# Cross-attention and experts: two attention operands of VectorE kept in PSUM, the biases folded

### Which function is being tuned?

```python
# attention: H = 16 heads of 8, projected to 64
Qr, Kr, Vr = (a.reshape(B, L, 16, 8) for a in (layernorm(x), ctx, ctx))
Q_, K_, V_ = Qr @ Wq + bq, Kr @ Wk + bk, Vr @ Wv + bv
scores = einsum('blhk,blgk->blhg', Q_, K_) / sqrt(64)
attn = softmax(scores, axis=-1)
x = x + einsum('blhg,blgv->blhv', attn, V_).reshape(B, L, 16 * 64) @ Wo + bo
# experts: 8, the best two of each token, 128 -> 512 -> 128
n = layernorm(x)
gate, index = top_k(softmax(n @ router_w), 2)
x = x + sum over the two of gate * (((n @ (wv * sv)) * gelu(n @ (w * s))) @ (w1 * s1))
```

### What was edited?

The queries stay in PSUM: the projection goes to bank 1 or bank 5 by turns, and qk reads it there; the ScalarE copy to q_sb is gone. The query bias is folded into the projection: the normalised x has 1 added to it (its 128 values then sum to 128), each weight gets the bias / 128, and the sum of the weights is taken off the bias. The key-bias term, till now column 8 of the projection and then a matmul against the identity, is now one matmul of xnT with that column of weights, broadcast, straight into the scores; so xnT is kept for four tiles. The sums z0 stay in PSUM, in columns 256 to 399 of the other parity's score bank, and are read there by the reciprocal and by z. The output projection moves from bank 5 to the second quarter of bank 4. Some declarations of tiles and semaphores are left out.

```diff
...
         xn = sb("xn", [P, 2, P])
-        xnT = sb("xnT", [P, 2, P])
-        q_sb = sb("q_sb", [P, 2, HD + 1, H])
+        xnT = sb("xnT", [P, G, P])
         qk = sb("qk", [P, 2, HD, H * H])
         neg_max = sb("neg_max", [P, 2, H])
         shifted = sb("shifted", [P, 2, H, H])
         sums_in = sb("sums_in", [P, 2, P + H, H])
         rowinv = sb("rowinv", [P, 2, H])
         pv, probs = sums_in[:, :, 0:P, :], sums_in[:, :, P:P + H, :]
-        z0 = sb("z0", [P, 2, P + H])
         z = sb("z", [P, 2, P])
...
                 return None
             return t, (AHEAD + j - lag) % 2
+
+        def quarter_of(j, lag):
+
+            return (AHEAD + j - lag) % G
+
+        def q_bank(b):
+
+            return bank[1 + 4 * b]
+
+        def z0_of(b):
+
+            return bank[3 - b][:, H * H:H * H + P + H]
...
                                              bias=shift[:, bass.ds(t, 1)]).then_inc(xn_ready, 1)
-                    if a := tile_at(g, j, -1):
-                        t, b = a
-                        act.wait_ge(q_psum, t + 1)
-                        if second_on(t):
-                            act.wait_ge(s_psum, t - 1)
-                        nc.scalar.copy(q_sb[:, b, :, :].rearrange("p i h -> p (i h)"), bank[1][:, 0:QW]).then_inc(q_ready, 1)
-
                     if a := tile_at(g, j, 1):
...
                         t, b = a
                         act.wait_ge(xnT_psum, t + 1)
-                        if second_on(t):
-                            act.wait_ge(q_psum, t - 1)
-                        nc.scalar.copy(xnT[:, b, :], bank[0][:, 0:P]).then_inc(xnT_ready, 1)
+                        if not isinstance(t, int) or t >= G:
+                            act.wait_ge(s_psum, t - (G - 1))
+                        nc.scalar.copy(xnT[:, quarter_of(j, -2), :], bank[0][:, 0:P]).then_inc(xnT_ready, 1)
                     if (a := group_at(g, j, PLACES)) and not last_group(a[0]):
...
                         t, b = a
                         act.wait_ge(o_psum, t + 1)
-                        nc.scalar.copy(x_sb[:, t, :], bank[5][:, 0:P]).then_inc(x2_ready, 1)
+                        nc.scalar.copy(x_sb[:, t, :], bank[4][:, P:2 * P]).then_inc(x2_ready, 1)
                     if (a := group_at(g, j, NORM)) and not (isinstance(g, int) and a == (NG - 2,)):
...
                 def value_turned():
-                    pe.wait_ge(setup_dve, 5)
-                    nc.tensor.transpose(bank[5][:, 0:P], o_projT[:, :], ident[:, :])
-                    nc.tensor.transpose(bank[5][0:HD, P:2 * P], out_biasT[:, :], ident[:, :]).then_inc(setup_pe, 1)
+                    pe.wait_ge(setup_dve, 4)
+                    nc.tensor.transpose(bank[7][:, 0:P], o_projT[:, :], ident[:, :])
+                    nc.tensor.transpose(bank[7][0:HD, P:2 * P], out_biasT[:, :], ident[:, :]).then_inc(setup_pe, 1)
                 def step(g, j):
                     if a := tile_at(g, j, -1):
                         t, b = a
                         pe.wait_ge(xnT_ready, t + 1)
-                        if first_on(t):
-                            pe.wait_ge(q_ready, t)
-                        else:
-                            pe.wait_ge(setup_dve, 4)
-                        nc.tensor.matmul(bank[1][:, 0:QW], xnT[:, b, :], q_proj[:, :, :].rearrange("p i h -> p (i h)"),
-                                         start=True, stop=False)
-                        nc.tensor.matmul(bank[1][:, 0:QW], ident[:, :], q_bias[:, :, :].rearrange("p i h -> p (i h)"),
-                                         start=False, stop=True).then_inc(q_psum, 1)
+                        if second_on(t):
+                            pe.wait_ge(qk_ready, t - 1)
+                        elif t == 0:
+                            pe.wait_ge(setup_dve, 3)
+                        nc.tensor.matmul(q_bank(b)[:, 0:P], xnT[:, quarter_of(j, -1), :],
+                                         q_proj[:, 0:HD, :].rearrange("p i h -> p (i h)"),
+                                         start=True, stop=True).then_inc(q_psum, 1)
                     if isinstance(g, int) and (g, j) == (-1, AHEAD):
...
                         if second_on(t):
                             pe.wait_ge(s_shifted, t - 1)
-                        nc.tensor.matmul(bank[2 + b][:, 0:H * H], ident[:, :],
-                                         q_sb[:, b, HD, :].unsqueeze(2).to_broadcast([P, H, H]), start=True, stop=False)
+                        nc.tensor.matmul(bank[2 + b][:, 0:H * H], xnT[:, quarter_of(j, 0), :],
+                                         q_proj[:, HD, :].unsqueeze(2).to_broadcast([P, H, H]), start=True, stop=False)
                         for i in range(HD):
...
                         pe.wait_ge(z_ready, t + 1)
                         if first_on(t):
-                            pe.wait_ge(zT_ready, t)
+                            pe.wait_ge(x2_ready, t)
                         nc.tensor.transpose(bank[4][:, 0:P], z[:, b, :], ident[:, :]).then_inc(zT_psum, 1)
                     if a := tile_at(g, j, 2):
                         t, b = a
                         pe.wait_ge(zT_ready, t + 1)
-                        if first_on(t):
-                            pe.wait_ge(x2_ready, t)
-                        nc.tensor.matmul(bank[5][:, 0:P], zT[:, b, :], o_proj[:, :], start=True, stop=False)
-                        nc.tensor.matmul(bank[5][:, 0:P], ones[0:HD + 1, :], out_bias[:, :], start=False, stop=False)
-                        nc.tensor.matmul(bank[5][:, 0:P], ident[:, :], x_sb[:, t, :], start=False, stop=True).then_inc(o_psum, 1)
+                        o = bank[4][:, P:2 * P]
+                        nc.tensor.matmul(o, zT[:, b, :], o_proj[:, :], start=True, stop=False)
+                        nc.tensor.matmul(o, ones[0:HD + 1, :], out_bias[:, :], start=False, stop=False)
+                        nc.tensor.matmul(o, ident[:, :], x_sb[:, t, :], start=False, stop=True).then_inc(o_psum, 1)
                     if a := group_at(g, j, NORM):
...
                         if second_on(t):
                             pe.wait_ge(hid_ready, t - 1)
+                        elif t == 1:
+                            pe.wait_ge(x2_ready, NT)
                         for psum, weights, ready in ((bank[1 + c % 2], g_tile, gate_psum), (bank[3 + c % 2], v_tile, val_psum)):
...
                         if second_on(t):
                             pe.wait_ge(yo_ready, t - 1)
-                        elif t == 0:
-                            pe.wait_ge(x2_ready, NT)
-                        else:
+                        elif t == 1:
                             pe.wait_ge(xn2T_ready, NG + 1)
...
                     dve.wait_ge(ln1_rstd, g + 1)
                     dve.wait_ge(ln1_mv, g * G + G)
-                    v.scalar_tensor_tensor(shift[:, at], mv[:, at, 0], -1.0, rstd[:, at], ALU.mult, ALU.mult).then_inc(ln1_shift, 1)
+                    v.scalar_tensor_tensor(shift[:, at], mv[:, at, 0], -1.0, rstd[:, at], ALU.mult, ALU.mult).then_inc(ln1_centre, 1)
+                    dve.wait_ge(ln1_centre, g + 1)
+                    v.tensor_scalar(shift[:, at], shift[:, at], 1.0, None, ALU.add).then_inc(ln1_shift, 1)
                 statistics(0)
                 dve.wait_ge(setup_pe, 1)
                 small(v.tensor_copy(qT_rep[:, :, :], bank[0][0:DK, 0:HD].unsqueeze(1).to_broadcast([DK, H, HD])))
-                small(v.tensor_copy(bq_rep[:, :], bank[0][0:DK, HD:HD + 1].to_broadcast([DK, P])))
+                small(v.tensor_reduce(wq_sum[:, :], bank[0][0:DK, 0:HD], AX_X, ALU.add))
+                small(v.tensor_scalar(bq_rep[:, :], bank[0][0:DK, HD:HD + 1].to_broadcast([DK, P]), wq_sum[:, 0:1], None,
+                                      ALU.subtract))
                 v.tensor_copy(kT[:, :], bank[0][0:DK, 16:17 + HD]).then_inc(setup_dve, 1)
...
                     dve.wait_ge(setup_pe, 4)
-                    v.tensor_copy(out_bias[0:HD, :], bank[5][0:HD, P:2 * P])
-                    v.tensor_copy(o_proj[:, :], bank[5][:, 0:P])
+                    v.tensor_copy(out_bias[0:HD, :], bank[7][0:HD, P:2 * P])
+                    v.tensor_copy(o_proj[:, :], bank[7][:, 0:P])
                     v.tensor_copy(sv_col[:, :], bank[6][:, 0:E * FC]).then_inc(sv_ready, 1)
...
                             t, b = out_of
                             dve.wait_ge(pv_ready, t + 1)
-                            v.tensor_reduce(z0[:, b, :], sums_in[:, b, :, :], AX_X, ALU.add).then_inc(z0_ready, 1)
+                            v.tensor_reduce(z0_of(b), sums_in[:, b, :, :], AX_X, ALU.add).then_inc(z0_ready, 1)
                         if stats_of:
...
                             t, b = out_of
                             dve.wait_ge(z0_ready, t + 1)
-                            v.reciprocal(rowinv[:, b, :], z0[:, b, P:P + H]).then_inc(inv_ready, 1)
+                            v.reciprocal(rowinv[:, b, :], z0_of(b)[:, P:P + H]).then_inc(inv_ready, 1)
                         if stats_of:
...
```

(17 more changed lines are left out.)

### What did one profiled run look like?

One profiled execution on the slowest core, in us unless ns is written; L12 is line 12 of the kernel. 1 busy time (PEld: TensorE's weight loads), 2 busy tenths in 40 slices (PEclk: granted clock), 3 DMA queues, 4 the chain that ended last, 5 costly groups with the idle time before them and its releaser, 6 DMA issues.

```text
span 327.7 us, 6044 instructions
## 1 busy us (share of the span) xinstructions
PE 263.0 (80%) x1619; PEld 233.1 (71%) x1620; DVE 236.3 (72%) x463; ACT 117.7 (36%) x297; POOL 182.4 (56%) x138
## 2 busy tenths in 40 slices
PE   7997779887997694994947968089999999999910
PEld 7975667566775573773736867089999999999910
DVE  3799999999999999999896444055555555555406
ACT  2431322334143341320325841045555555555300
POOL 7995559599755999159850736623333333333320
PEclk9997997798779689599675968569999999999965
DMA  6999920000000000000012112202211111100039
GB/s 182 222 347 335 305 91 3 0 1 2 0 1 16 8 8 33 0 1 16 8 43 57 51 35 73 73 18 75 76 47 43 46 45 48 47 24 16 14 100 285
DMA packets 22505, 22.88 MB, mean 70 GB/s; under 512 B 2716, under 2 KB 17984, under 8 KB 22354
## 3 DMA queue, kind: packets, MB, share of 16 engines
q1 hardware_dynamic: 18700, 17.30, 17.5%
q0 software_dynamic: 2528, 4.77, 4.5%
q10 hardware_dynamic: 1254, 0.55, 0.6%
HBM read 16.26 MB, written 6.80 MB: 70 GB/s over the span
## 4 chain that ended last, share of the span: by engine, by line
PE 45%; DVE 24%; issue 14%; POOL 7%; another core or an unknown queue 4%; DMA 2%; ACT 2%; SPq 0%; DVEq 0%; POOLq 0%; ACTq 0%
PE bank L855 21%; PE bank L874 10%; DVE qk L1017 8%; DVE z L986 6%; PE bank L774 4%; POOL sums_in L301 3%; PE bank L698 2%; DMA sums_in<-expert_out 2%; POOL rstd L464 2%; DVE z L1005 2%; PE bank L844 1%; DVE neg_max L1030 1%; PE bank L821 1%; DVE shifted L1039 1%
## 5 line engine op out<-in xcount | busy, mean ns | idle before, releaser
L301 POOL TENSOR_TENSOR sums_in<-sums_in,ctx_ig 128x2048 f32<-128x2048 f32 x15 | 67.5, 4500 | 27.6 <-ACT sums_in L570 27.2
L516 POOL DMA_INDIRECT expert_out<-yo,xs x39 | 37.8, 970 | 68.9 <-DVE yo L1210 67.7
L774 PE MATMUL bank<-qk,ident 128*128 128x256 f32 x256 | 68.9, 430 | 0.0
L774 PEld LDWEIGHTS bank<-qk,ident 128*128 128x128 f32 x256 | 57.5, 225 | 10.7
L502 POOL DMA_INDIRECT routed<-rows,pos x32 | 34.9, 1091 | 21.8 <-issue 15.9
L1017 DVE TENSOR_TENSOR qk<-q_sb,ctx_ig 128x2048 f32<-128x2048 f32 x16 | 45.0, 2819 | 1.2 <-ACT q_sb L563 1.1
L855 PE MATMUL bank<-xsT,g_tile 128*128 128x128 f32 x312 | 44.0, 287 | 0.0
L874 PE MATMUL bank<-w_sb,ctx_sb 128*128 x312 | 42.9, 282 | 0.0
L855 PE MATMUL bank<-xsT,v_tile 128*128 128x128 f32 x312 | 42.3, 280 | 0.0
L1200 DVE TENSOR_TENSOR ctx_sb<-bank,ctx_sb 128x512 f32<-128x512 f32 x39 | 27.0, 691 | 20.6 <-PE bank L855 15.5
L986 DVE TENSOR_REDUCE z<-sums_in 128x144 f32<-128x2304 f32 x16 | 40.7, 2545 | 0.1
(11 more groups left out here) (164 smaller groups left out, 348.5 us busy)
## 6 DMA issues: line engine op xcount, KB each, us to landing
xs<-routed SPq DMA_DIRECT2D x39, 65.0 KB, 1.8
g_sb<-in_L_ffn_w_dram SPq DMA_DIRECT2D x1, 2048.0 KB, 12.2
g_scale<-in_L_ffn_s_dram SPq DMA_DIRECT2D x1, 2048.0 KB, 16.9
v_sb<-in_L_ffn_wv_dram SPq DMA_DIRECT2D x1, 2048.0 KB, 27.5
sums_in<-expert_out SPq DMA_DIRECT2D x3, 512.0 KB, 4.8
x_sb<-in_x_dram SPq DMA_DIRECT2D x4, 256.0 KB, 5.5
ctx_sb<-in_ctx_dram SPq DMA_DIRECT2D x4, 256.0 KB, 6.0
out_dram<-x_sb SPq DMA_DIRECT2D x3, 256.0 KB, 2.9
```

The costliest lines, as they stand in the source:

```text
L301: return eng.tensor_tensor(pv[:, b, :, :].rearrange("p (h i) g -> p h i g", h=H), probs[:, b, :, :].unsqueeze(2).to_broadcast([P, H, HD, H ...
L516: pool.indirect_dma_start(out=expert_out[:, :], out_offset=bass.IndirectOffsetOnAxis(ap=xs_i[:, t % XB, P:P + 1], axis=0), in_=yo[:, t % X ...
L774: mm = nc.tensor.matmul(bank[2 + b][:, 0:H * H], ident[:, :], qk[:, b, i, :], start=False, stop=(i == HD - 1))
```

### How long did it take before?

| | |
|---|---|
| device time, median of 3 | 314.25 us (311.87 to 316.17) |
| profiled execution, span | 327.7 us |
| busy: PE, DVE, ACT, POOL | 80%, 72%, 36%, 56% |
| qk multiply (DVE, L1017) of tile 2 starts | 20.11 us |
| the same of tile 15 | 152.87 us |
| share of the chain that ended last: PE, DVE, issue, POOL | 45%, 24%, 14%, 7% |

### What happened to the run time?

The edit saved 6.2% of the run time.

| | before | after |
|---|---|---|
| device time, median | 313.38 us (311.87 to 316.17) | 296.12 us (291.31 to 298.32) |
| ratio | | 0.938, 95% interval 0.933 to 0.943 |
| span of the profiled execution | 327.7 us | 295.4 us |
| VectorE busy | 236.3 us | 208.5 us |
| qk of tile 2, of tile 15 starts | 20.11, 152.87 us | 25.29, 132.64 us |

A forecast was written before the change was run, and what follows sets the result against it. VectorE, partly waiting, was taken to set the pace before, TensorE with its hand-overs after: (10.2 - 8.2) us x 13 steps = 26 us gained, expert stage unchanged, giving 288 us, range 276 to 300.

The forecast's parts named there:

- VectorE waits inside instructions, and a PSUM operand frees it: VectorE's attention multiplies: wait during GpSimd's 4.49 us multiply; a small operation took 0.19 us with PSUM, 0.70 in SBUF.
- About 41 us of stall, most of it in z, of which 26 reach the end: Normalising multiply 37.4 us against 4.6, query-key multiply 45.0 against 36.5, over 16 tiles; 26 us gained at the end.
- 8.2 us a step, 26 us gained over 13 steps: The step's loop, 13 steps in 132.8 us: each goes from 10.2 to an estimated 8.2 us, gaining 26 us.
- under 1 us: Setup: cost claimed for the three small VectorE operations that the change adds.
- TensorE with its hand-overs of about 7.6 us sets the new step: Step after the change: 3.62 us of score matmuls plus some 4 us of transposes, projections and ScalarE hand-overs, not overlapping.
- routing work: Extra work in the step, given no size alone; with a clock below full, included in the 8.2 us estimate.
- The rival, 316 us, if the multiplies still wait with an operand in PSUM: Two-operand multiplies still wait for GpSimd; longer setup and stricter bank order cost 2 us; chance of slower 0.03.

### Why was the prediction right, and where its sum was not?

**The main cause.** The time fell by 17.3 us, from 313.4 to 296.1, because two attention multiplies of VectorE, the query-key multiply and the normalising multiply z, now have an operand in PSUM and no longer wait for GpSimd's multiply of 4.5 us. z fell from 37.4 to 4.7 us over 16 tiles, the query-key multiply from 45.0 to 36.5 us. Both are needed for the gain. With only the summed values in PSUM the kernel took 311.6 us (before 312.8); with everything changed but the queries read from an SBUF copy 312.3 us (before 313.2); with everything but the summed values 305.7 us (before 312.8). These three are the runs that show it: the gain of 17 us is not the sum of the parts. TensorE's clock is no rival: from about 26 to 59 us of the traces it was granted 0.90 of full speed before and after alike, and a step without a group's end took 8.2 to 9.3 us there before, 6.6 to 7.0 after.

**VectorE waits inside instructions, and a PSUM operand frees it: right.** It was argued from one small pair of rows, 0.19 against 0.70 us. After the change z took 0.29 and the query-key multiply 2.28 us inside a running GpSimd multiply. Cutting GpSimd's multiply into quarters, with all operands left in SBUF, brought the wait in one step down to 0.3 and 1.07 us. In ten tiles z then waited at most 1.1 us, about one quarter; in three it waited through several quarters and took 3.2 to 5.4 us, and why is open.

**About 41 us of stall, most of it in z, of which 26 reach the end: the direction held, the size was too large.** The forecast counted each multiply's stall as its own, 33 us in z and 8 in the query-key multiply. Both are gone from these multiplies, but VectorE's busy time fell by 27.8 us, not 41: three small operations, with all inputs in SBUF, took over waits and hold VectorE for 4.42, 4.45 and 4.45 us. The runs showed a wait that passes to the next instruction of that kind: with z freed alone, 33 us of z turned into 20 us more for the query-key multiply (45.0 to 65.2), other waits took the rest, and 1.3 us were gained. The loop that set the pace, GpSimd's multiply, then the query-key multiply, maximum, subtraction, exponential, and GpSimd again, took 8.2 us in a plain step with z waiting and 8.0 with z freed. In the kernel after, both multiplies run beside GpSimd and a plain step takes 6.75 us.

**8.2 us a step, 26 us gained over 13 steps: the mean was right, the terms were not, and one term was missing.** From the query-key multiply of tile 2 to that of tile 15 the trace has 107.35 us for 13 steps, 8.26 each, a gain of 25.4 against the 132.8 of before. But the count began at tile 2's start. There, the kernel before still had 4.3 us of stall ahead of it (6.61 us for a 2.28 us multiply, ending at 26.7 us), which the sum took as removed; in the kernel after the same wait fell earlier, on an added 128 x 4 operation that took 4.42 us, and tile 2's multiply ended at 27.6. So 5.2 of the 25.4 us were given back: at tile 15 the kernel is 152.87 - 132.64 = 20.2 us ahead. This is the first step that failed: the added small operations stood in the sum at "under 1 us", and the stall in front of tile 2 as gone, where it only changed its place.

The second lies behind tile 15's start, where the sum let nothing happen. The first three rows are of the kernel after, the last is of the one before:

```profile
139.80 4.47 POOL L310 TENSOR_TENSOR sums_in<-sums_in,ctx_ig 128x2048 f32<-128x2048 f32 x1
139.84 4.45 DVE L1062 SCALAR_TENSOR_TENSOR shift<-mv,rstd 128x4 f32<-128x4 f32 x1 [3.11 <-POOL rstd L473]
151.72 2.28 DVE L310 TENSOR_TENSOR sums_in<-sums_in,ctx_ig 128x2048 f32<-128x2048 f32 x1
166.38 2.29 DVE L301 TENSOR_TENSOR sums_in<-sums_in,ctx_ig 128x2048 f32<-128x2048 f32 x1
```

At the third group's end VectorE waited 3.1 us for GpSimd's rstd (the reciprocal root of the second layer norm) and then 4.45 us inside the small product of mean and rstd. At the last tile's probability multiply, which VectorE makes itself, the lead is down to 166.38 - 151.72 = 14.7 us. From there to the end the kernel after took 143.7 us, and the five experiments 144.4 to 146.7. The profiled execution of before took 150.5 even without its gap, so it can't serve for that stretch. An estimate from these rows: 14.7 and the 2.1 us between 143.7 and the 145.8 of the kernel before with its GpSimd multiply in quarters make 16.8, near the 17.3 timed; each is one execution.

**TensorE with its hand-overs of about 7.6 us sets the new step: right for the plain steps, but over-sized.** A plain step after the change takes 6.75 us. In the one from 38.8 us on, TensorE stood still only 0.9 us, each time for a copy or activation of ScalarE, while VectorE waited 0.5 us for the score matmuls and GpSimd 2.2; so TensorE's chain did set it. In all VectorE waited for the score matmuls only 4.8 us between 27 and 135 us. What brings the mean up to 8.26 lies at the group ends, which the sum had as "routing work" without a size:

```profile
DVE shift L1062 <- POOL rstd L473: 5.2, 2, 3.0
DVE neg_max L1034 <- PE bank L775: 4.8, 8, 1.4
```

These are the two longest waits of VectorE between 27 and 135 us after the change (us in total, times, longest). With the 5.2 us comes the 4.45 us stall of the small product behind them: the step across the first group's end took 13.9 us. When GpSimd made that small product itself, the step took 10.3 us and the kernel 292.5 us, though the intervals of the two kernels overlap. The estimate of 8.2 came out right by luck: one term too high for the plain steps stood for another that was too low for the group ends.

**The rival, 316 us, if the multiplies still wait with an operand in PSUM,** is refuted: the query-key multiply took 2.28 us inside a GpSimd multiply of 4.52. Reading PSUM cost the large multiply nothing (2.286 us mean, undisturbed from SBUF 2.28).

### What carries over to other kernels?

When an instruction's mean is far above its shortest case, find what was running on the other engine; here a VectorE multiply with both inputs in SBUF lasted until GpSimd's multiply ended. Before counting that stall as gain, look at the next instruction in the queue: if it needs the same thing, it takes the wait over, and only freeing every one of them in the loop brings the whole gain (here 1.3 us for z alone, 7 for the query-key multiply with the shorter hand-over of the queries, 17 for all). Then look for the small ones: an operation of 4 elements per partition held VectorE for 4.4 us.

### What did the hardware show that was not expected?

- The exclusion works both ways. In the kernel before, GpSimd's pow on 128 x 4 took 2.97 us when the query-key multiply had just begun, and about 1.0 us otherwise; with GpSimd's multiply in quarters, four took 7.02 us with VectorE's query-key multiply among them, and 4.92 us without. An indirect DMA of GpSimd issued 0.09 us after that multiply's start took 3.09 us in the kernel before, most others about 1.0; in the kernel after, one issued 0.4 us after the start of the multiply that reads PSUM took 0.97.
- An operation with one input in SBUF can wait as well: the added tensor_scalar on 128 x 4, 0.17 us alone, took 4.42 us. VectorE's sums over SBUF (128 x 2304, 2.55 us), the reciprocal (0.23) and the statistics (0.28) did not get longer beside GpSimd's multiply. The Trainium skill, "SBUF — State Buffer", section "Who interferes with whom", names tensor_scalar and copy as able to take the shared ports, under conditions on their operands, and tensor_reduce as one that never does on trn2; the rows agree on tensor_scalar and tensor_reduce.
- VectorE wrote its sums into a PSUM bank (2.552 us mean) as fast as into SBUF (2.545 us).
